# Layer 1 batch by batch, with its first batch's products inside layer 0's last FFN group

### Which function is being tuned?

```python
def _L0_ffn_ref(x, w_gate, w_up, w_down):     # fp4_linear quantises x and w in blocks of 16
    h = silu(fp4_linear(x, w_gate)) * fp4_linear(x, w_up)
    return fp4_linear(h, w_down)

def _L1_attn_ref(x, W_q, b_q, W_k, b_k, W_v, b_v, W_o, b_o):      # 16 heads of 8, linear attention
    q, k, v = heads(x @ W_q.T + b_q), heads(x @ W_k.T + b_k), heads(x @ W_v.T + b_v)
    dec = jnp.exp(-jnp.arange(N) / N)[None, None, :, None]
    qf, kf = relu(q) * dec, relu(k) * dec
    KV, Ksum = jnp.einsum('bhnd,bhne->bhde', kf, v), kf.sum(axis=2)
    denom = jnp.einsum('bhnd,bhd->bhn', qf, Ksum) + EPS
    out = jnp.einsum('bhnd,bhde->bhne', qf, KV) / denom[..., None]
    return join_heads(out) @ W_o.T + b_o

def _L1_ffn_ref(x, weight, aux_weight1, aux_weight2, bias):
    return jnp.tanh(x @ weight @ aux_weight1 @ aux_weight2 + bias)

for l in range(4):
    x = x + ga * attn_l(layernorm(x) * (1 + ca) + sa)
    x = x + gb * ffn_l(layernorm(x) * (1 + cb) + sb)
# L2 attn: causal softmax attention, 16 heads, rotary;  L2 ffn: mixture of 8 experts
```

### What was edited?

- Layer 1's mixer and FFN become one set of functions. What the first batch needs up to its state (turning, queries, keys, values, decay) is issued inside layer 0's FFN: on TensorE ahead of the last group's down products, on ScalarE around the last group's squares, on VectorE behind the last quantisation. The first state's products lie between the last group's down products.
- The second batch's turning, queries, keys and values lie between the first batch's quotients, outputs and FFN, and the second batch's quotients and outputs behind the first batch's FFN. PSUM banks are assigned anew for this.
- Layer 2 turns and multiplies the chunks of the first batch before those of the second, and VectorE no longer waits for all turns.
- The load of two expert weights for layer 2's FFN is issued by SyncE behind layer 2's second spill, not when layer 1 starts.

```diff
+    def place(stage, c, first):
+        if stage not in (first, first + 1):
+            return NCH * stage + c
+        return NCH * first + c // CPB * 2 * CPB + (stage - first) * CPB + c % CPB
...
+        TURN, QUERY, STATE, FOLD = 0, 4, 4, 1
+        KEYS = (2, 3, 1, 0, 3, 6, 1, 2)
+        DEN, NUM = (1, 2, 3, 1), (5, 7, 6, 2)
+        x_at = lambda stage, c: place(stage, c, 2) + 1
...
+        def tensor_ahead():
+            pe.wait_ge(*ld["rest"])
+            pe.wait_ge(l1_const, ROWS3)
+            pe.matmul(ps[:, FOLD, 0:D], wf[:, 1, :], wf[:, 0, :], start=True, stop=True).then_inc(l1_w_mm, 1)
+            turn_chunk(0)
+            pe.wait_ge(l1_w_out, 1)
+            pe.matmul(ps[:, FOLD, 0:D], w12T[:], wf[:, 2, :], start=True, stop=True).then_inc(l1_w_mm, 1)
+            queries(0)
+            keys_values(0)
+            turn_chunk(1)
+            queries(1)
+            keys_values(1)
+        def tensor(h_all):
+            turn_chunk(2)
+            pe.wait_ge(*h_all)
+            quotients(0)
+            quotients(1)
+            queries(2)
+            pe.wait_ge(x_new, x_at(1, NCH - 1))
+            keys_values(2)
+            turn_chunk(3)
+            outputs(0)
+            outputs(1)
+            queries(3)
+            keys_values(3)
+            state(1)
+            ffn_turned(0)
+            ffn_product(0)
+            quotients(2)
+            ffn_turned(1)
+            ffn_product(1)
+            quotients(3)
+            outputs(2)
+            outputs(3)
+            for c in range(CPB, NCH):
+                ffn_turned(c)
+                ffn_product(c)
...
+        def scalar_ahead(nr):
+            if nr == 0:
+                ac.wait_ge(*ld["rest"])
+                ac.wait_ge(l1_w_mm, 1)
+                ac.activation(w12T[:], ps[:, FOLD, 0:D], ACT.Copy).then_inc(l1_w_out, 1)
+                modulated(0)
+                ac.wait_ge(l1_w_mm, 2)
+                ac.activation(l1_w123[:], ps[:, FOLD, 0:D], ACT.Copy).then_inc(l1_w_out, 1)
+                query_features(0)
+            else:
+                key_features(0)
+                modulated(1)
+                query_features(1)
+                key_features(1)
+        def scalar():
+            modulated(2)
+            ac.wait_ge(dec_set, 3)
+            reciprocals(0)
+            query_features(2)
+            key_features(2)
+            modulated(3)
+            query_features(3)
+            key_features(3)
+            ffn_features(0)
+            ffn_features(1)
+            reciprocals(1)
+            ffn_features(2)
+            ffn_features(3)
...
+        def vector_ahead():
+            dv.wait_ge(*ld["rest"])
+            for b in range(B):
+                dv.tensor_copy(v[:, b * TPB:(b + 1) * TPB, D], decc[:]).then_inc(dec_set, 1)
+            dv.memset(eps[:], L1_EPS).then_inc(dec_set, 1)
+            for p in range(2 * PAIRS):
+                values(p)
+        def vector():
+            quotient(0)
+            quotient(1)
+            values(4)
+            values(5)
+            mixer_closed(0)
+            values(6)
+            values(7)
+            normalise(3, 0)
+            mixer_closed(1)
+            state_parts(1)
+            normalise(3, 1)
+            ffn_closed(0)
+            ffn_closed(1)
+            normalise(4, 0)
+            quotient(2)
+            quotient(3)
+            normalise(4, 1)
+            mixer_closed(2)
+            mixer_closed(3)
+            normalise(3, 2)
+            normalise(3, 3)
+            ffn_closed(2)
+            ffn_closed(3)
+            normalise(4, 2)
+            normalise(4, 3)
...
+        def gpsimd_ahead():
+            gp.wait_ge(*ld["rest"])
+            for c in range(CPB):
+                decay(c)
+        def gpsimd():
+            biased(0)
+            biased(1)
+            decay(2)
+            decay(3)
+            for b in range(B):
+                for stage in (3, 4):
+                    for c in range(b * CPB, (b + 1) * CPB):
+                        deviations(stage, c)
...
-                close_chunk(1, g)
+                dv.wait_ge(x_new, NCH + g + 1)
+                measure(g)
+                if g == 1:
+                    normalise(2, 0)
+                elif g == 2:
+                    l1_state_parts()
+                    normalise(2, 2)
+                elif g == 3:
+                    normalise(2, 3)
             quantise_h(0)
             for c in range(EARLY, NCH):
@@ -1227,12 +1569,16 @@
                     dv.wait_ge(hid, g + 1)
                     dv.wait_ge(hq, min(g + 2, NG))
                     quantise_hidden(g, flat)
+                    if g == NG - 1:
+                        l1_vector()
                 if g + 2 < NG:
                     quantise_h(g + 2)
                 for d in downs:
                     x_add(d)
                 for u_ in ups:
                     hidden(u_)
+                if g == NG - 2:
+                    normalise(2, 1)
         def gpsimd():
             for g in range(NG):
@@ -1247,8 +1593,10 @@
                 gp.tensor_tensor(hg, xn[:, g * G:(g + 1) * G, :], bc(1), ALU.mult).then_inc(*g_step.up())
                 gp.wait_ge(*g_step.now())
                 gp.tensor_tensor(hg, hg, bc(0), ALU.add).then_inc(hm_ready, 1)
-            for c in range(NCH):
+            for c in range(NCH - 1):
                 deviations(2, c)
+            l1_gpsimd()
+            deviations(2, NCH - 1)
         def tensor():
             pe.wait_ge(f0_quant, 3)
@@ -1303,7 +1651,7 @@
                 pe.wait_ge(*at)
                 for _ in range(3):
-                    pe.matmul(ps[:, 0, 0:FI], ident[:], wguT[:, 0, :], start=True, stop=True)
+                    pe.matmul(ps[:, 5, 0:FI], ident[:], wguT[:, 0, :], start=True, stop=True)
             pe.wait_ge(wt, WT_GU)
             keep_busy(half_way[0])
@@ -1312,6 +1660,9 @@
             for downs, ups in rounds:
                 if downs and not ups and downs[0] == NG - 1:
                     pe.wait_ge(xq, NG)
+                    pe.wait_ge(silu, 2 * NT)
+                    l1_tensor()
+                    pe.wait_ge(h_out, NT - G)
                     keep_busy(half_way[1])
                 for d in downs:
                     turn_down(d * G)
@@ -1320,6 +1671,8 @@
                         if j + 1 < G:
                             turn_down(d * G + j + 1)
                         down(d * G + j)
+                        if d == NG - 1 and j == 1:
+                            l1_state()
                     for u_ in ups:
                         gate_up(u_ * G + j)
@@ -1365,310 +1718,42 @@
                     for u_ in ups:
                         gate_up(u_ * G + j)
                     if g < NG and j == (0 if ups else G - 1):
+                        if g == NG - 1:
+                            l1_scalar(0)
                         square(g)
+                        if g == NG - 1:
+                            l1_scalar(1)
         half_way = []
         vector()
         gpsimd()
         tensor()
         scalar()
+        return h_out, NT
     with ExitStack() as ctx:
-        layer0_ffn(ctx)
+        h_out_f0 = layer0_ffn(ctx)
...
     def load_late(stage, groups):

         x_ready(sp, stage)
...
-    load_late(2, (("f2i", ("w_f2_in", "w_f2_up")),))
-    with ExitStack() as ctx:
-        layer1_mixer(ctx)
-    with ExitStack() as ctx:
-        layer1_ffn(ctx)
+    F2_FIRST = ("w_f2_in", "w_f2_up")
+    late_tiles(F2_FIRST)
...
         def tensor():
-            turn(4, 3)
...
             pe.wait_ge(*ld["rest"])
+            turn_chunk(0)
+            turn_chunk(1)
             for u, (c, j) in enumerate(units):
+                if u == 2:
+                    turn_chunk(2)
+                    turn_chunk(3)
...
         def scalar():
-            modulate(2, 0, 3)
+            for c in range(CPB):
+                modulate_chunk(2, 0, 3, c)
             for splits, _ in turns:
                 for u, i in splits:
...
+                    if (u, i) == (0, 0):
+                        for late in range(CPB, NCH):
+                            modulate_chunk(2, 0, 3, late)
...
         def vector():
-            dv.wait_ge(ln_tr, NCH * 4)
             for splits, u in turns:
...
             stack(0)
             stack(1)
             spill_parts(1)
+            load_late(4, (("f2i", F2_FIRST),))
```

More of the change, by code:

```diff
@@ L159, in deviations @@
         ts = slice(c * TPC, (c + 1) * TPC)
-        gp.wait_ge(ln_stat, NCH * stage + c + 1)
+        gp.wait_ge(ln_stat, place(stage, c, 3) + 1)
         gp.tensor_scalar(rstd[:, ts], meanvar[:, ts, 1], LN_EPS, None, ALU.add).then_inc(*g_step.up())
@@ L165, in normalise @@
     def normalise(stage, c):
-        dv.wait_ge(ln_rstd, NCH * stage + c + 1)
+        dv.wait_ge(ln_rstd, place(stage, c, 3) + 1)
         for t in range(c * TPC, (c + 1) * TPC):
@@ L182, in normalised @@
     def normalised(e, stage, c):
-        e.wait_ge(ln_xn, NCH * stage + c + 1)
```

(79 more changed lines are left out.)

367 lines of the change are left out of this document (172 added, 195 removed).

### Where does the old version spend its time?

How to read it: one execution, slowest core, us unless ns; L and a number is a source line. 1 busy time by engine, 2 the same in 40 slices (tenths; PEclk the granted TensorE clock), 3 DMA queues, 4 the chain that set the end, 5 groups by cost and what they waited for, 6 DMA issues and landing times. The chain is left out here.

```text
span 1149.1 us, 18561 instructions
## 1 busy us (share of the span) xinstructions
PE 921.6 (80%) x5611; PEld 561.4 (49%) x5611; DVE 837.8 (73%) x1639; ACT 633.5 (55%) x1368; POOL 518.8 (45%) x505
## 2 busy tenths in 40 slices
PE   5997799999677866568888888877999276978991
PEld 3532344544445543222223232256999254866981
DVE  6788999999999467778777787167544459886333
ACT  3478799897243353317666667835544266235432
POOL 2047799899501413301111121125563458426773
PEclk9888899999877997759999999968999679968996
DMA  9000000000000300510011110043110200001114
GB/s 321 1 1 1 1 1 1 1 1 1 1 1 0 147 1 17 148 29 12 22 29 30 29 29 2 3 186 104 41 45 25 83 1 1 1 32 42 52 48 124
DMA packets 28014, 46.29 MB, mean 40 GB/s; under 512 B 8720, under 2 KB 16408, under 8 KB 26896
## 3 DMA queue, kind: packets, MB, share of 16 engines
q1 hardware_dynamic: 22672, 34.66, 9.7%
q0 software_dynamic: 4096, 8.35, 2.5%
q10 hardware_dynamic: 1152, 2.10, 0.5%
HBM read 34.45 MB, written 12.58 MB: 41 GB/s over the span
## 5 line engine op out<-in xcount | busy, mean ns | idle before, releaser
L2116 DVE TENSOR_REDUCE sb_l_mxp<-ps 128x2 f32<-128x1024 f32 (+3 forms) x152 | 171.3, 1163 | 42.1 <-PE ps L1929 37.9
L1057 POOL TENSOR_TENSOR sb_gs<-sb_hs,sb_xp 128x512 f32<-128x512 f32 x128 | 162.3, 1302 | 18.0 <-PE ps L685 12.9
L2059 ACT ACTIVATE sb_l_pT<-ps 128x512 f32<-128x512 f32 (+3 forms) x256 | 111.4, 519 | 77.2 <-PE ps L1984 76.0
L685 PE MATMUL ps<-sb_gs,sb_ident 128*128 128x512 f32 x256 | 132.2, 607 | 0.2
L3080 PE MATMUL ps<-sb_hT,sb_f_shared 128*128 x936 | 118.6, 276 | 1.9 <-ACT sb_hT L3113 1.9
L3080 PEld LDWEIGHTS ps<-sb_hT,sb_f_shared 128*128 128x128 f32 x936 | 110.8, 192 | 3.1 <-issue 2.5
L1984 PE MATMUL ps<-sb_l_qk 51*128 51x512 bf16 (+3 forms) x384 | 88.9, 335 | 18.3 <-ACT sb_l_pT L2059 8.3
L3121 ACT ACTIVATE sb_f_hid<-ps 128x512 f32<-128x512 f32 x78 | 46.6, 597 | 74.0 <-PE ps L3080 73.9
L3180 POOL DMA_INDIRECT moe_y<-sb_f_rows,sb_f_rowi x64 | 64.0, 1000 | 51.7 <-DVE sb_f_rows L3152 37.3
L3091 PE MATMUL ps<-sb_sw_f_out,sb_f_hid 128*128 x624 | 82.7, 276 | 0.9 <-DVE sb_f_hid L3141 0.6
L959 ACT ACTIVATE sb_dA<-sb_dt,sb_negA 128x512 f32<-128x512 f32 x109 | 77.8, 713 | 7.2 <-DVE sb_hs L862 6.6
(11 more groups left out here) (415 smaller groups left out, 2097.8 us busy)
## 6 DMA issues: line engine op xcount, KB each, us to landing
sb_sw_f_in<-w_f_in SPq DMA_DIRECT2D x2, 2048.0 KB, 9.9
sb_sw_f_out<-w_f_out SPq DMA_DIRECT2D x2, 2048.0 KB, 12.4
sb_l_qk<-spill SPq DMA_DIRECT2D x112, 32.0 KB
spill<-sb_l_parts SPq DMA_DIRECT2D x12, 256.0 KB, 3.0
moe_y<-c_f_zero SPq DMA_DIRECT2D x1, 2048.0 KB, 9.9
sb_sw_f_up<-w_f_up SPq DMA_DIRECT2D x1, 2048.0 KB, 12.2
moe_h<-sb_f_rows SPq DMA_DIRECT2D x8, 256.0 KB, 4.4
sb_f_rows<-moe_y SPq DMA_DIRECT2D x8, 256.0 KB, 6.0
```

The lines of the kernel that those rows point to most:

```text
L685: pe.matmul(ps[:, 4 + e * CPB + hf, :], ident[:], gs[:, p % SL, :], start=False, stop=n == DS - 1).then_inc(acc, 1)
L1057: gp.tensor_tensor(gs[:, q % SL, :], hs[:, q % SL, :], cs[:, k % 2, hf * CH:(hf + 1) * CH], ALU.mult).then_inc(times_c, 1)
L2059: ac.activation(pT[e % 3][:, h, 0:width], ps[:, bank[n_bank], 0:width], ACT.Exp, scale=L2_SCALE).then_inc(exped, 1)
L2116: dv.tensor_reduce(dst, src, AX_X, ALU.max).then_inc(max_out, 1)
```

### How fast was the old version?

| what | us |
| --- | --- |
| median of three runs | 1147.49 |
| the profiled execution | 1150.39 |
| its span | 1149.1 |
| PE busy | 921.6 (80%) |
| DVE (VectorE) busy | 837.8 (73%) |
| ACT (ScalarE) busy | 633.5 (55%) |
| POOL (GpSimd) busy | 518.8 (45%) |

### Did it help?

Run time went down by 1.1%.

| what | before | after |
| --- | --- | --- |
| median, us | 1149.8 (4 runs) | 1136.93 (4 runs) |
| profiled execution, us | 1150.39 | 1143.17 |
| its span, us | 1149.1 | 1141.9 |

The ratio is 0.989 (95% interval 0.9852 to 0.9928). The changed kernel timed again with more rounds gave 1133.88 against 1151.13 us, ratio 0.9853 (0.9832 to 0.9875). So it is faster by 1.1 to 1.5%, 13 to 17 us. The second timing had been expected at a ratio of 0.988 to 0.990, and came out a little lower.

What follows compares the result with a forecast made beforehand. Latency, not any one engine, bounds the stretch; the last addition at 385.4, about 35 us of VectorE work and 10 of stalls put layer 2's first rotation near 431 instead of 446.69, 15 to 16 us gained: 1132.5 us, range 1125 to 1141.

Steps and rivals of the forecast that it cites:

- the first batch's chain: Layer 1's turning, queries, keys and values under layer 0's last quantisation: 10 to 11 us, from near 365 to near 376.
- The price: At layer 0's last FFN addition: moved from 378.92 to about 385.4 us by the work put ahead, 6.5 us lost.
- VectorE's work: From the last FFN addition to layer 2's first rotation: about 35 us still owed, which alone gives 420.
- the stalls behind it: Waits left by the order of steps, between the last FFN addition and layer 2's first rotation: together about 10 us.
- the logarithms and exponentials: ScalarE's Ln and Exp of each batch in layer 1, one of three stalls put at about 10 us together.
- the wait for the second batch's first keys: In layer 1, the wait for batch 1's keys, one of three stalls put at about 10 us together.
- the second batch's chain: Its transposes, product and tanh in layer 1, one of three stalls put at about 10 us together.
- Layer 2's wait: Ahead of layer 2's first rotation: 4.02 us of waiting goes, as chunk 0's products no longer wait for the last chunk.
- The strongest way to the other side: In layer 2, two 2,048 KB loads hold up stacks and maximum rows for attention; the gain is eaten, 1152.5 us.
- The 20 us: Time the two 2,048 KB loads were said to take in layer 2, from 7.7 and 12.2 us to landing.

### Why was the prediction right?

The forecast was 1132.5 us, a gain of 15 us, with a range of 1125 to 1141; the kernel took 1136.93 against 1149.8, a gain of 12.9, and 1133.88 against 1151.13 when timed again. It started from 1147.5 us, the median then known; 2.3 of its 4.4 us of error in the time come from there, and the other 2.1 from the gain.

**The main cause.** The gain comes from the stretch between layer 0's last FFN groups and layer 2's first rotation, which fell from 87.0 to 73.5 us (72.6 in a repeat), not because an engine got less to do but because its waits were filled. VectorE was busy 54.4 us of it before and 55.3 after. Its idle time fell from 32.6 to 18.2 us. Two parts carry this: the hiding of the first batch's products inside layer 0's FFN, and the interleaving, the second batch's keys and values between the first batch's steps. With the first batch's products put back behind the FFN alone, the stretch took 82.9 us; with the second batch's keys put back ahead of the first quotients alone, 88.5, and the kernel took 1151.35 us, no faster than before the change. The third part is layer 2: with all its turns first again, the stretch took 78.3.

**The hiding, and what it costs.** The prediction said that the first batch's chain of 10 to 11 us fits under the quantisation and pushes the last FFN addition back by 6.5 us. The chain took 9.8 us, and the addition came 4.35 us later. The price was put too high by 2 us, most of it because the chain ended 15.0 us into the stretch and not 16.3.

**VectorE's work and the stalls behind it.** From the last addition on, the prediction counted about 35 us of VectorE work and 10 us of stalls, 45.6 us in all. Measured were 49.95 us with 35.9 of work, so 14 us of stalls. The stalls are the term that was mis-sized, by 4 us. Of these, 2.3 to 3.2 us were TensorE's clock, which the prediction didn't consider for the last chain: TensorE idled 4.64 us for the second batch's quotients, and then outputs, turns and products ran at about half speed (outputs 3.55 us for what takes 2.05, products 2.08 for what takes 1.16). With filler matmuls in the two gaps the stretch took 70.3 us at a granted clock of 1.00, against 73.5 and 72.6 without; 46.7 us of it lay behind the last addition, with 10.95 us of stalls.

That these are nearly the predicted 10 us is in part luck. The prediction listed the logarithms and exponentials, the wait for the second batch's first keys, and the second batch's chain. The trace of the changed kernel has 1.75, 1.8 and, with the slow clock, 4.9 us for these. Another 4.0 us stand ahead of normalisations that wait for GpSimd's reciprocal deviations (1.47, 0.38, 1.19, 0.47 and 0.47 us), which the list doesn't name. No run removed them, so what they cost is read from the trace only. The work was right as a sum, though 2 us of it are waiting of another kind: the last normalisation took 3.15 us instead of 1.1, beside a GpSimd addition. With that removed on top of the fillers (and a table load moved) the stretch was still 70.1 us, since the first quotient waits for ScalarE's reciprocals anyway.

The errors of both terms went in opposite directions, 2.15 us too much for the addition and 4.35 too little behind it: the first rotation was forecast 15.7 us earlier, and came 11.0 us earlier in the profiled execution, 13.5 if counted from the same point in the code.

**Layer 2's wait.** The 4.02 us of waiting ahead of the first rotation were said to go. They went: the first rotation follows the last normalisation at once, and with the turns put back it waited 4.69 us.

**The strongest way to the other side**, that the two 2,048 KB loads hold up layer 2's stacks, didn't happen. From the first rotation to the first score it took 62.0 us, 62.4 before, and 60.5 with the loads ahead of the first spill. In the changed kernel they are issued at 473.2 and 474.2 us behind the stacks of both first steps and land 9.5 and 13.3 us later, by 487.5, while the next transfer that the queue has to issue comes at 492.6 us. The 20 us that the prediction put on them were a sum of two times that overlap: before the change the loads were issued at 380.96 and 381.34 us and landed 7.7 and 12.2 us later, both within 12.6 us. What it is worth that they left layer 1 is not tested, as no run puts them back; with the hiding and the interleaving undone and the loads still gone, the stretch took 92.1 us, so no gain from it shows.

**What the sum didn't see.** The plan has three parts. The prediction summed one timeline with all of them in it and gave a price to two only, the hiding's delay and layer 2's wait. What a part brings depends on the others: hiding is worth 9.4 us with interleaved keys and 3.7 without, interleaving 14.9 with the hiding and 9.2 without. And the order that gives the change its name, the first batch's FFN ahead of the second batch's quotients, brings nothing by itself: with the whole mixer ahead of the FFN, hiding and interleaving kept, the stretch took 72.0 us and the kernel 1135.34. Part of what the interleaving is worth goes with the clock: without it TensorE was busy 65.4 us on the same products instead of 59.0, at a granted clock of 0.83 instead of 0.91.

The profiled execution lost another 3.8 us behind the first rotation, with a stretch of 40 us in the attention at a granted clock of 0.88, against 0.98 before. In the profiled execution of the second timing the same kernel took 701.5 us from the first rotation to the end, against 702.4 before the change and 706.2 in the first. So this loss is a difference between executions and not one of the change; what sets it off stays open.

### What carries over to other kernels?

Where no engine is full, the time is that of a chain of short steps, and it gets shorter only if other work lies ready for each of its waits: put independent work (the other batch's keys) between the steps, in the queues of all engines at once. Price such parts together, or undo each alone in the finished version, since a part that fills holes is worth only as much as there are holes and work for them. Work hidden ahead of something critical delays that by its whole length less the slack; here 9.8 us of products, and 1.95 us for the state behind them, cost 4.35.

### What was not expected of the hardware?

- TensorE's granted clock cost as much as a wait on the path. Over the stretch it was 0.91 in the changed kernel, 0.83 with the second batch's keys ahead of the first quotients, and 1.00 with fillers (matmuls whose results nobody reads) in the two gaps of the last chain; of its two levels, 1.2 and 2.4 GHz, the lower one held from 421.9 to 431.5 us (mean 0.50), behind waits of 4.64 and 3.58 us. In the kernel's second profiled execution it ended earlier: the second FFN product took 1.16 us where it had taken 2.08, and the stretch was 0.9 us shorter. The Trainium skill says in "TensorE: Matmul & The Clock Gate", in "What's actually happening", that the throttled state is the default and that activity releases it. The traces agree: with seven small matmuls in each gap the granted clock stayed at 1.00, and the stretch was 2.3 to 3.2 us shorter.
- VectorE's normalisation of four 128x128 tiles took 1.1 us alone and 3.15 beside GpSimd's 128x1024 addition, in both places where the two met: the last chunk's in the changed kernel, the third chunk's with the addition moved earlier. In each it ended about 0.9 us after the addition did. Two quotients of VectorE with a PSUM operand took 1.29 us beside the same addition, and 1.29 without.
- ScalarE loaded a table of 1.28 us before each logarithm and again before each exponential, 2.56 us per batch on the path to the quotients in the changed kernel. The Trainium skill says in "ScalarE: Activation LUTs", in "Table sets: the hidden batching unit", that a logarithm and an exponential share a set and need one load. The traces here show two, and the measurement decides: a logarithm issued ahead moved the first load and left the second.
